# One core, gated cross-attention and mixture-of-experts block: in the attention stage, TensorE's value projection moves ahead of the transposes of the normalized rows, and the router's products behind the next batch's projections

## The chip, the cores and the metric

The kernel runs on one core of a Trainium2 chip (trn2). The metric is the device time of one execution in microseconds, taken as the median of several runs; one further execution was recorded by the hardware profiler.

## What is computed

The input `x` has 32 batches of 128 rows of 256 numbers, and each batch has 128 context rows of the same width. The block is (reference, cut):

```python
x = x + tanh(g_xattn[0]) * attention(layernorm(x), ctx, ctx, w_q, b_q, w_k, b_k, w_v, b_v, w_o, b_o)
x = x + tanh(g_ffn[0]) * moe(layernorm(x), Wg, W1, b1, W2, b2, Ws1, bs1, Ws2, bs2)

# attention: 16 heads of 16; softmax(q k^T / 4) v, then the output projection
# moe, on T = 4096 rows:
logits = x @ Wg                        # 8 experts
probs = softmax(logits)
vals, idx = top_k(probs, 2)
weights = vals / (sum(vals) + 1e-9)
out = sum over the two experts of weight * (silu(x @ W1[e] + b1[e]) @ W2[e] + b2[e])
out = out + 0.1 * (silu(x @ Ws1 + bs1) @ Ws2 + bs2)
```

## The kernel before

There are two stages. The first (`attention`) takes one batch of 128 rows per step, does attention, the second layer norm and the routing, and scatters each row to its two experts' regions in DRAM. The second (`experts`) multiplies blocks of 256 rows with their expert's weights, and then runs the shared expert and the combination. The change lies in the first stage alone.

Every product in that stage is done in halves: a float32 operand is split into a float16 high part and a float16 rest, and the helper `three` issues high x high, high x rest and rest x high as three matmuls (lines 82 to 84). ScalarE makes the high part out of PSUM, VectorE the rest (PSUM minus high part).

The stage is a software pipeline of steps t = -2 to 34, in which each engine runs its own `step(t, par)` in a fixed order written out by hand; engines meet only at semaphores, and each engine does its instructions in order. In step t TensorE does, before the change:

1. the query and key projections of batch t (line 646 with the bias at 647: 4 groups of 7 matmuls, 28 in all, 128 columns each),
2. the transposes of the softmax weights of batch t-1 in four groups (line 623), each waiting for ScalarE's exponentials (line 402),
3. the transposes of the attention output of batch t-2 (line 661) and of the normalized rows and the context of batch t+1 (lines 669 and 671),
4. the output projection of batch t-2 (lines 677 and 678),
5. weights times values for batch t-1 (lines 629 to 631) and scores of batch t (line 695),
6. the rank products of batch t-3 for the routing (lines 705 and 706),
7. the transposes of the normalized rows `xn2` of batch t-2 (line 713), once GpSimd has written these rows,
8. the value projection of batch t+1 (lines 722 and 723: 7 matmuls of 256 columns),
9. the router's products of batch t-2 (line 728: 6 matmuls of 8 columns), once `xnt`, the transposed rows in two halves, is ready.

What hangs on points 7 and 9: VectorE writes the residual row sum `x2` of batch t-2 (line 524) and its statistics (528, 530); GpSimd makes variance, root and normalized rows (342, 344, 354); TensorE transposes them (713); ScalarE writes the high part of `xnt` (444); VectorE writes its rest (555), takes the last of four maxima of the scores of batch t (483), and then starts the routing of batch t-2, which waits for TensorE's router products through the semaphore `lr_mm`:

```python
if routes or places:
    dve.wait_ge(lr_mm, t - 1)
    wait(dve, rexp_ready, t - 3)
    if places:
        dve.tensor_tensor(rowno[:], rank_ps, expert_row[:], ALU.add).then_inc(pos_self, 1)
    if routes:
        dve.tensor_scalar(lr[:], logit_ps, 1 / WSCALE, None, ALU.mult).then_inc(lr_ready, 1)
```

The routing (lines 567 to 613) is a row of small VectorE instructions: positions, logits, their maximum, top two, indices, masks. In the midst of it stand the statistics of the first layer norm of batch t+2 (573, 580), which GpSimd waits for (342 to 361). Behind it stands VectorE's step t+1, which begins with the rests of values, queries and keys (495, 498, 501). ScalarE takes the router's exponentials (450, waiting for VectorE's line 577) between the third and the fourth group of the softmax exponentials (402), and starts its next step (410, 415, 417) only after the fourth. GpSimd scatters the rows of batch t-3 (368) once their positions are there (599).

PSUM is full: the value projection and the output projection share one bank region, so the value projection waits until VectorE has read the output projection (`x2_ready`, line 720); the query and key projections share a bank with the weights-times-values product and wait for VectorE's line 548 (`on_ready`, line 641). The transposes of `xn2`, the router's products and the rank products lie in one bank, in columns of their own. `xnt` and `xn2` have two buffers each.

SyncE issues the stage's loads and stores (rows of `x` and context, expert weights, `x2`, and `xnt` once line 555 has written it); the loads of batch t+2 wait for the transposes at lines 669 and 671.

Of the kernel before, what the change touches and what calls it, by code (L numbers as in the profile page):

```python
# [14 lines left out]
P = 128  # L15
NB = 32
D = 256
KB = D // P
# [22 lines left out]
def live(b, n):  # L41

    return not isinstance(b, int) or 0 <= b < n
# [35 lines left out]
def three(eng, out, stationary, moving, start, stop):  # L79


    eng.matmul(out, stationary[0], moving[0], start=start, stop=False)  # L82
    eng.matmul(out, stationary[0], moving[1], start=False, stop=False)  # L83
    return eng.matmul(out, stationary[1], moving[0], start=False, stop=stop)  # L84
# [56 lines left out]
def attention(nc, v):  # L141
# [3 lines left out]
    ident, ones, zeros, msum = v["ident"], v["ones"], v["zeros"], v["msum"]  # L145
# [4 lines left out]
    with ExitStack() as st:  # L150
        def buf(name, shape, dt=F32):
            return sb(st, name, shape, dt)

        def two(name, shape, dt=F32):
            return [buf(f"{name}{i}", shape, dt) for i in range(2)]

        def hl(name, shape):

            return [buf(f"{name}_{i}", shape, F16) for i in "hl"]
# [3 lines left out]
        wg32, wg_hl = buf("wg32", [P, KB, E]), hl("wg", [P, KB, E])  # L163
# [30 lines left out]
        xn2 = two("xn2", [P, D])  # L194
        xnt = two("xnt", [P, 2, KB, P], F16)
# [18 lines left out]
        xnt_ps = t1[:, 0:D].rearrange("p (n k) -> p n k", n=KB)  # L214
        logit_ps = t1[:, D:D + E]
        rank_ps = t1[:, D + E:D + 2 * E]

        def four(g):
            return ps[:, g, :].rearrange("p (n k) -> p n k", n=4)
# [396 lines left out]
        @block.tensor  # L616
        def _(pe):
            pe.wait_ge(const_ready, 1)

            def turn(b, g, par):  # L620
                pe.wait_ge(p_ready, GRP * b + g + 1)
                for i in range(4):
                    ins = pe.transpose(four(g)[:, i, :], p[par][:, 4 * g + i, :], ident[:])
                ins.then_inc(pt_mm, 1)

            def attend(b, g, par):
                pe.wait_ge(pt_ready, GRP * b + g + 1)
                for i, h in enumerate(heads(g)):
                    pe.matmul(av_ps[:, h, :], pt[g][0][:, i, :], vals[par][0][:, h, :], start=True, stop=False)
                    pe.matmul(av_ps[:, h, 0:DH], pt[g][0][:, i, :], vals[par][1][:, h, :], start=False, stop=False)  # L630
                    ins = pe.matmul(av_ps[:, h, :], pt[g][1][:, i, :], vals[par][0][:, h, :], start=False, stop=True)
                ins.then_inc(av_mm, 1)

            def parts(tiles, *at):
                return [tile[(slice(None), *at)] for tile in tiles]

            def step(t, par):
                b = t
                if live(b, NB):
                    pe.wait_ge(acts_ready, b + 1)  # L640
                    wait(pe, on_ready, b - 1)
                    for n, w in ((0, WQ), (KB, WK)):
                        for d in range(KB):
                            cols = slice(d * P, (d + 1) * P)
                            for k in range(KB):
                                three(pe, qk_ps[:, n + d, :], parts(wa, w, k, cols), parts(acts[par], n + k), k == 0, False)
                            ins = pe.matmul(qk_ps[:, n + d, :], bias[:, w, cols], ones[:], start=False, stop=True)
                    ins.then_inc(qk_mm, 1)
                b = t - 1
                if live(b, NB):  # L650
                    for g in range(GRP):
                        turn(b, g, 1 - par)
                b = t - 2
                if live(b, NB):
                    pe.wait_ge(on_ready, b + 1)
                    if live(t, NB):
                        pe.wait_ge(v_ready, t + 1)
                    else:
                        wait(pe, x2_ready, b)
                    for k in range(KB):  # L660
                        ins = pe.transpose(ot_ps[:, k, :], on[:, k * P:(k + 1) * P], ident[:])
                    ins.then_inc(ot_mm, 1)
                b = t + 1
                if live(b, NB):
                    pe.wait_ge(xn_ready, b + 1)
                    pe.wait_ge(in_loaded[1 - par], 32 * half(b, 1 - par) + 32)
                    wait(pe, acts_ready, b)
                    for k in range(KB):
                        pe.transpose(t0v[:, k, :], xn[1 - par][:, k * P:(k + 1) * P], ident[:])
                    for k in range(KB):  # L670
                        ins = pe.transpose(t0v[:, KB + k, :], cs[1 - par][:, k * P:(k + 1) * P], ident[:])
                    ins.then_inc(acts_mm, 1)
                b = t - 2
                if live(b, NB):
                    pe.wait_ge(ot_ready, b + 1)
                    for k in range(KB):
                        three(pe, o_ps, parts(ot, k), parts(wa, WO, k), k == 0, False)
                    pe.matmul(o_ps, ones[:], bias[:, WO, :], start=False, stop=True).then_inc(oproj_mm, 1)
                for pair in (range(GRP),):
                    b = t - 1  # L680
                    if live(b, NB):
                        if live(t, NB):
                            pe.wait_ge(qk_ready, t + 1)
                        for g in pair:
                            attend(b, g, 1 - par)
                    b = t
                    if live(b, NB):
                        pe.wait_ge(qk_ready, b + 1)

                        wait(pe, pt_ready, GRP * (b - 1) + pair[-1] + 1)  # L690
                        for d in range(KB):
                            for i, j in ((0, 0), (0, 1), (1, 0)):
                                for g in pair:
                                    r = slice(32 * g, 32 * g + 32)
                                    ins = pe.matmul(ps[:, g, D * d:D * d + D], q[par][i][r, d, :],  # L695
                                                    km[par][j][r, d, :, :].rearrange("p i k -> p (i k)"),
                                                    start=(i == j), stop=(i == 1))
                                    if d == KB - 1 and i == 1:
                                        ins.then_inc(s_mm, 1)
                if live(t - 2, NB) or live(t - 3, NB):  # L700
                    wait(pe, lr_ready, t - 2)
                b = t - 3
                if live(b, NB):
                    pe.wait_ge(route_ready, b + 1)
                    pe.matmul(rank_ps, before[:], mask[1 - par][:], start=True, stop=False)
                    ins = pe.matmul(rank_ps, ones[:], msum[1 - par][:], start=False, stop=True)
                    if not live(t - 2, NB):
                        ins.then_inc(lr_mm, 1)
                b = t - 2
                if live(b, NB):  # L710
                    pe.wait_ge(xn2_ready, b + 1)
                    for k in range(KB):
                        ins = pe.transpose(xnt_ps[:, k, :], xn2[par][:, k * P:(k + 1) * P], ident[:])  # L713
                    ins.then_inc(xnt_mm, 1)
                if isinstance(t, int) and t == FIRST + 1:
                    pe.wait_ge(attn_w_ready, 1)
                b = t + 1
                if live(b, NB):
                    pe.wait_ge(acts_ready, b + 1)
                    wait(pe, x2_ready, b - 2)  # L720
                    for k in range(KB):
                        three(pe, v_ps, parts(acts[1 - par], KB + k), parts(wa, WV, k), k == 0, False)
                    pe.matmul(v_ps, ones[:], bias[:, WV, :], start=False, stop=True).then_inc(v_mm, 1)
                b = t - 2
                if live(b, NB):
                    pe.wait_ge(xnt_ready, b + 1)
                    for k in range(KB):
                        ins = three(pe, logit_ps, [xnt[par][:, i, k, :] for i in range(2)], parts(wg_hl, k),
                                    k == 0, k == KB - 1)
                    ins.then_inc(lr_mm, 1)  # L730
            steps(pe, FIRST, LO, HI, LAST, step)


# [458 lines left out]
```

## Time and profile before

| | |
|---|---|
| median of 3 runs | 1176.62 us (1176.41 to 1178.31) |
| the profiled execution's own time | 1177.05 us |
| its span, first to last instruction | 1175.2 us |
| mean granted TensorE clock in it | 0.894 of full |

In the profile PE is TensorE's matmuls, PEld its weight loads, DVE is VectorE, ACT ScalarE, POOL GpSimd and SP SyncE. A time stands in microseconds from the start of the span. Names such as L713 are line numbers of the kernel before. Waits are given as the instruction that waited, the instruction that released it, the sum of the waits, their number and the longest. The granted clock (PEclk) is a share of full speed; 1.00 is 2.4 GHz and 0.50 is 1.2 GHz. In the timeline the second number of a row is the time it took, from its first instruction to the end of its last; matmuls overlap, so their cost is read from start to start. The buffer of `xn2` shares its name with `xn` in the profile's rows, as numbers are left out.

### The profile page before, as it was taken

How to read it: one execution, taken by the hardware profiler on the slowest of the kernel's cores; microseconds unless marked ns; L12 is line 12 of the kernel's file. 1: busy time of each engine (PE TensorE's matmuls, PEld its weight loads, DVE VectorE, ACT ScalarE, POOL GpSimd, SP SyncE). 2: the span in 40 equal slices, each digit the busy share in tenths (PEclk: the TensorE clock that was granted, in tenths of full speed). 3: DMA queues.
4: the chain of work that ended last, by engine and by line, in shares of the span. 5: the costliest groups of instructions: out<-in, count | busy, mean ns of one | idle time of the engine just before them, and what ended most of it. 6: DMA issues, size and time to landing. Idle time of an engine off the chain costs nothing.

```text
span 1175.2 us, 31229 instructions
## 1 busy us (share of the span) xinstructions
PE 950.1 (81%) x10109; PEld 834.2 (71%) x10110; DVE 667.1 (57%) x1475; ACT 637.3 (54%) x1505; POOL 317.4 (27%) x440
## 2 busy tenths in 40 slices
PE   3676667777776666640999999999999998999997
PEld 2566666666565555520898998999899897888886
DVE  4788888888888888843333323323323332455455
ACT  2766666666666666620655555554554553544542
POOL 5234444444444444330000000000000002445443
PEclk9778787777788888855999999999999999999999
DMA  4333222233223222115211111111111112333333
GB/s 137 106 111 98 95 92 84 97 98 98 94 93 98 86 95 96 46 54 184 65 56 45 45 54 46 43 54 53 36 54 54 43 37 89 103 106 124 118 107 100
DMA packets 84089, 96.71 MB, mean 82 GB/s; under 512 B 9416, under 2 KB 77648, under 8 KB 84048
## 3 DMA queue, kind: packets, MB, share of 16 engines
q1 hardware_dynamic: 73296, 75.01, 20.1%
q0 software_dynamic: 6144, 16.79, 4.4%
q10 hardware_dynamic: 4608, 4.37, 1.2%
q8 instruction: 25, 0.41, 0.1%
q14 instruction: 16, 0.13, 0.0%
HBM read 60.74 MB, written 35.39 MB: 82 GB/s over the span
## 4 chain that ended last, share of the span: by engine, by line
PE 43%; DMA 4%; DVE 3%; issue 1%; SPq 1%; ACT 1%; ACTq 1%; POOL 0%; DVEq 0%; POOLq 0%
PE ps L82 14%; PE ps L84 14%; PE ps L83 14%; DMA xg<-xnt_dram 2%; PE ps L1119 1%; DMA out<-og 1%; DMA b_sb<-in_b 1%; DVE og L1083 1%; SPq L882 0%; DVE cg L1080 0%; DVE cg L1075 0%; ACTq L924 0%; SPq L867 0%; ACT a L966 0%; ACT a_h L972 0%
## 5 line engine op out<-in xcount | busy, mean ns | idle before, releaser
L943 ACT ACTIVATE a<-ps,b_sb 128x256 f32<-128x256 f32 x312 | 130.5, 472 | 159.1 <-PE ps L84 156.6
L402 ACT ACTIVATE p<-ps,mx 128x128 f32<-128x128 f32 x512 | 142.9, 390 | 120.0 <-DVE mx L483 120.0
L82 PE MATMUL ps<-xbt_h,w_h 128*128 128x256 f16 x624 | 171.0, 274 | 3.4 <-DVE xbt_l L1035 3.4
L83 PE MATMUL ps<-xbt_l,w_h 128*128 128x256 f16 x624 | 170.9, 274 | 0.0
L84 PE MATMUL ps<-xbt_h,w_l 128*128 128x256 f16 x624 | 170.8, 274 | 0.0
L82 PE MATMUL ps<-w_h,a_h 128*128 x624 | 170.1, 273 | 0.1
L83 PE MATMUL ps<-w_l,a_h 128*128 x624 | 170.1, 273 | 0.0
L84 PE MATMUL ps<-w_h,a_l 128*128 x624 | 170.1, 273 | 0.0
L908 POOL COPY ig<-pos_all 128x1 uint32 (+1 forms) x64 | 8.7, 178 | 515.3 <-DMA ydisp<-og 451.5
L1035 DVE TENSOR_TENSOR xbt_l<-ps,xbt_h 128x512 f16<-128x512 f32 x39 | 27.0, 692 | 207.9 <-ACT xbt_h L948 207.9
L1039 DVE TENSOR_TENSOR a_l<-a,a_h 128x2048 f16<-128x2048 f32 x39 | 89.4, 2293 | 83.8 <-ACT a_h L952 83.8
L713 PE MATMUL ps<-ident,xn 128*128 128x128 f32 x64 | 20.5, 420 | 113.3 <-POOL xn L354 113.3
L342 POOL TENSOR_SCALAR var<-mv 128x1 f32<-128x1 f32 x64 | 40.9, 640 | 246.0 <-DVE mv L530 126.3
L966 ACT ACTIVATE a<-ps,bs_sb 128x256 f32<-128x256 f32 x128 | 53.3, 472 | 96.1 <-PE ps L84 91.4
L713 PEld LDWEIGHTS ps<-ident,xn 128*128 128x128 f32 x64 | 8.6, 190 | 116.4 <-POOL xn L354 116.4
L1058 DVE TENSOR_TENSOR a_l<-a,a_h 128x2048 f16<-128x2048 f32 x16 | 36.7, 2292 | 87.5 <-ACT a_h L972 87.5
L483 DVE TENSOR_REDUCE mx<-ps 128x4 f32<-128x512 f32 x128 | 84.3, 682 | 0.2 <-PE ps L695 0.2
L487 DVE TENSOR_TENSOR pt_l<-ps,pt_h 128x512 f16<-128x512 f32 x128 | 81.9, 683 | 0.3 <-ACT pt_h L394 0.3
L912 POOL DMA_INDIRECT yg<-ydisp,ig x64 | 73.5, 1148 | 24.1 <-issue 14.6
L82 PE MATMUL ps<-xg,ws_h 128*128 128x256 f16 x256 | 70.6, 276 | 11.4 <-DMA xg<-xnt_dram 11.3
L952 ACT ACTIVATE a_h<-a 128x2048 f16<-128x2048 f32 x39 | 74.5, 1911 | 2.6
L368 POOL DMA_INDIRECT xdisp<-xn,pos x64 | 65.4, 1022 | 33.1 <-DVE pos L599 18.5
(193 smaller groups left out, 2894.4 us busy)
## 6 DMA issues: line engine op xcount, KB each, us to landing
stage<-in_w SPq DMA_DIRECT2D x32, 512.0 KB, 3.5
xb<-xdisp SPq DMA_DIRECT2D x39, 256.0 KB, 2.6
ydisp<-og SPq DMA_DIRECT2D x39, 256.0 KB, 2.2
xs<-in_x SPq DMA_DIRECT2D x32, 128.0 KB, 2.1
cs<-in_ctx SPq DMA_DIRECT2D x32, 128.0 KB, 2.1
xr<-in_x SPq DMA_DIRECT2D x32, 128.0 KB, 2.1
x_dram<-x SPq DMA_DIRECT2D x32, 128.0 KB, 3.4
xnt_dram<-xnt SPq DMA_DIRECT2D x32, 128.0 KB, 1.7
```

What stands on the lines that cost most here:

```text
L82: eng.matmul(out, stationary[0], moving[0], start=start, stop=False)
L83: eng.matmul(out, stationary[0], moving[1], start=False, stop=False)
L84: return eng.matmul(out, stationary[1], moving[0], start=False, stop=stop)
L368: pool.indirect_dma_start(out=v["xdisp"], out_offset=bass.IndirectOffsetOnAxis(pos[1 - par][:, k:k + 1], 0), in_=xn2[1 - par][:], in_offse ...
L402: ins = act.activation(p[par][:, n, :], ps[:, g, i * P:(i + 1) * P], ACT.Exp, bias=mx[par][:, n:n + 1])
L483: dve.tensor_reduce(mx[par][:, 4 * g:4 * g + 4], four(g), AX, ALU.max, negate=True).then_inc(smax, 1)
L487: dve.tensor_tensor(pt[g][1][:], four(g), pt[g][0][:], ALU.subtract).then_inc(pt_ready, 1)
L912: pool.indirect_dma_start(out=yg[par][:, k, :], out_offset=None, in_=v["ydisp"], in_offset=bass.IndirectOffsetOnAxis(ig[par][k][:], 0)).th ...
L943: ins = act.activation(a32[:, f * R:(f + 1) * R], h_ps(f), ACT.Silu, scale=1 / WSCALE, bias=b1_sb[:, bass.ds(own_e * FB + f, 1)])
L952: act.activation(a[par][0][:], a32[:], ACT.Copy).then_inc(a_hi, 1)
L966: ins = act.activation(a32[:, f * GB * P:(f + 1) * GB * P], h_ps(f), ACT.Silu, scale=1 / WSCALE, bias=bs1_sb[:, f:f + 1])
L1039: dve.tensor_tensor(a[par][1][:], a32[:], a[par][0][:], ALU.subtract)\
```

## The change

On TensorE's order alone: the transposes of `xn2` (point 7) and the value projection (point 8) change places, and the router's products (point 9) go to the next step, behind the query and key projections of the next batch. There they read the other `xnt` buffer. What each of them computes, waits for and signals stays.

```diff
                                 three(pe, qk_ps[:, n + d, :], parts(wa, w, k, cols), parts(acts[par], n + k), k == 0, False)
                             ins = pe.matmul(qk_ps[:, n + d, :], bias[:, w, cols], ones[:], start=False, stop=True)
                     ins.then_inc(qk_mm, 1)
+                b = t - 3
+                if live(b, NB):
+                    pe.wait_ge(xnt_ready, b + 1)
+                    for k in range(KB):
+                        ins = three(pe, logit_ps, [xnt[1 - par][:, i, k, :] for i in range(2)], parts(wg_hl, k),
+                                    k == 0, k == KB - 1)
+                    ins.then_inc(lr_mm, 1)
                 b = t - 1
                 if live(b, NB):
                     for g in range(GRP):
...
                     ins = pe.matmul(rank_ps, ones[:], msum[1 - par][:], start=False, stop=True)
                     if not live(t - 2, NB):
                         ins.then_inc(lr_mm, 1)
-                b = t - 2
-                if live(b, NB):
-                    pe.wait_ge(xn2_ready, b + 1)
-                    for k in range(KB):
-                        ins = pe.transpose(xnt_ps[:, k, :], xn2[par][:, k * P:(k + 1) * P], ident[:])
-                    ins.then_inc(xnt_mm, 1)
                 if isinstance(t, int) and t == FIRST + 1:
                     pe.wait_ge(attn_w_ready, 1)
                 b = t + 1
...
                     pe.matmul(v_ps, ones[:], bias[:, WV, :], start=False, stop=True).then_inc(v_mm, 1)
                 b = t - 2
                 if live(b, NB):
-                    pe.wait_ge(xnt_ready, b + 1)
+                    pe.wait_ge(xn2_ready, b + 1)
                     for k in range(KB):
-                        ins = three(pe, logit_ps, [xnt[par][:, i, k, :] for i in range(2)], parts(wg_hl, k),
-                                    k == 0, k == KB - 1)
-                    ins.then_inc(lr_mm, 1)
+                        ins = pe.transpose(xnt_ps[:, k, :], xn2[par][:, k * P:(k + 1) * P], ident[:])
+                    ins.then_inc(xnt_mm, 1)
             steps(pe, FIRST, LO, HI, LAST, step)
```

## Rows read from the trace of the kernel before

**Rows 1.** Windows: us, busy time of each engine, PEclk, DMA share, GB/s.

```profile
54.17:498.26 444.09, 312.24 (x4230) 270.54 (x4230) 375.20 (x1067) 289.95 (x869) 198.48 (x227) 0.81 0.29 93
298.91:314.50 15.59, 11.05 (x146) 9.78 (x147) 13.11 (x38) 10.06 (x30) 7.00 (x8) 0.82 0.25 86
314.50:329.76 15.26, 10.44 (x146) 8.86 (x147) 13.01 (x38) 9.99 (x30) 7.00 (x8) 0.84 0.32 100
```

**Rows 2.** Waits from 54 to 500 us: total us, times, longest us.

```profile
PE ps L713 <- POOL xn L354: 106.7, 30, 3.7
...
DVE xnt L555 <- ACT xnt L444: 28.5, 30, 1.1
...
DVE q_l L498 <- ACT km_h L417: 6.8, 14, 1.3
...
DVE rowno L567 <- PE ps L84: 2.7, 14, 0.2
```

**Rows 3.** Timeline of all engines, one step from `x2` to the routing's end.

```profile
309.87 0.48 DVE L524 SCALAR_TENSOR_TENSOR x<-ps,tgate,xr 128x256 f32<-128x256 f32 x1
...
310.61 0.17 PE L706 MATMUL ps<-msum,ones 128*128 128x8 f16 x1
...
313.21 1.24 POOL L354 TENSOR_SCALAR xn<-x,mv,rs 128x256 f32<-128x256 f32 x1 [0.18 <-POOL rs L344]
...
314.50 0.56 PE L713 MATMUL ps<-ident,xn 128*128 128x128 f32 x2 [3.72 <-POOL xn L354]
314.86 0.42 PE L82 MATMUL ps<-wa_h,acts_h 128*128 128x256 f16 x1
...
315.10 0.39 ACT L444 ACTIVATE xnt<-ps 128x256 f16<-128x256 f32 x1 [1.04 <-PE ps L713]
...
315.86 0.68 DVE L483 TENSOR_REDUCE mx<-ps 128x4 f32<-128x512 f32 x1
...
316.14 0.42 PE L723 MATMUL ps<-bias,ones 128*128 128x256 f16 x1
...
316.74 0.17 DVE L567 TENSOR_TENSOR rowno<-ps,expert_row 128x8 f32<-128x8 f32 x1 [0.20 <-PE ps L84]
...
317.78 1.12 ACT L402 ACTIVATE p<-ps,mx 128x128 f32<-128x128 f32 x4
...
319.83 0.16 DVE L613 TENSOR_TENSOR msum<-msum,mask 128x8 f16<-128x8 f16 x1
```

**Rows 4.** Timeline, transposes and routing's start in the step before, and the next step's transposes.

```profile
298.91 0.69 PE L713 MATMUL ps<-ident,xn 128*128 128x128 f32 x2 [3.08 <-POOL xn L354]
...
301.27 0.17 DVE L567 TENSOR_TENSOR rowno<-ps,expert_row 128x8 f32<-128x8 f32 x1
...
329.76 0.69 PE L713 MATMUL ps<-ident,xn 128*128 128x128 f32 x2 [3.73 <-POOL xn L354]
```

**Rows 5.** Timeline of TensorE, matmuls of the query and key projections.

```profile
316.69 0.31 PE L83 MATMUL ps<-acts_l,wa_h 128*128 128x128 f16 x1
...
317.97 0.28 PE L647 MATMUL ps<-ones,bias 128*128 128x128 f16 x1
...
318.15 0.22 PE L83 MATMUL ps<-acts_l,wa_h 128*128 128x128 f16 x1
...
318.82 0.22 PE L647 MATMUL ps<-ones,bias 128*128 128x128 f16 x1
```

**Rows 6.** Windows as in rows 1: TensorE's clock in three stretches of two steps.

```profile
298.91:304.30 5.39, 5.39 (x45) 4.85 (x46) 3.41 (x17) 4.06 (x17) 1.65 (x3) 0.50 0.50 170
310.80:314.50 3.70, 0.00 (x0) 0.00 (x1) 3.56 (x8) 1.14 (x4) 2.92 (x3) 1.00 0.14 44
314.80:318.00 3.20, 3.20 (x29) 2.71 (x27) 1.97 (x9) 2.90 (x12) 0.23 (x1) 0.50 0.47 161
```

**Rows 7.** Timeline, a late step at full clock and without a value projection.

```profile
498.26 0.44 PE L713 MATMUL ps<-ident,xn 128*128 128x128 f32 x2 [2.90 <-POOL xn L354]
...
500.09 0.15 DVE L567 TENSOR_TENSOR rowno<-ps,expert_row 128x8 f32<-128x8 f32 x1
```

## The prediction

> **What bounds the kernel now.** I read the granted clock and the busy times first, then the waits, then one step in the timeline. The stage with the change is the first 520 us of the span; the windows give 444.09 us for the 29 steps from the transposes of batch 0 to those of batch 29, 15.3 us each, with VectorE busy for 375.20 (84%), TensorE for 312.24 (70%), ScalarE for 289.95 [rows 1]. No engine is full, so the bound is a loop of waits, and the question is through which instructions it goes.
>
> The longest wait of TensorE is the one that the change fills: it waits for GpSimd's normalized rows ahead of their transposes, 106.7 us in 30 times [rows 2]. But a wait of an engine that is not on the loop is no loss. The timeline of one step shows the loop: GpSimd's rows end at 314.45, the transposes start at 314.50, ScalarE's high part at 315.10, VectorE's last maximum runs from 315.86 to 316.54, the routing starts at 316.74 and its last instruction at 319.83 [rows 3]. From the routing VectorE goes straight into its next step, and the next transposes come at 329.76 [rows 4], 13.02 us after the routing's start (13.23 in the step before, from 301.27 to 314.50 [rows 3, 4]). In these 13 us VectorE waits little: for ScalarE's `xnt` 28.5 us in 30 times, which lies ahead of the routing, and for the keys 6.8 us in 14 [rows 2]. So a step is two pieces: from the transposes to the routing's start, 2.36 us in one step (298.91 to 301.27) and 2.24 in the next [rows 3, 4], mean 2.30; and 13.1 us of VectorE's own work. What the change does to the first piece, it does to the step.
>
> TensorE's router products are already what ends last there: VectorE waits for them 2.7 us in 14 times, 0.2 at most [rows 2]. There is no slack ahead of them.
>
> **What moves, part by part.**
>
> *The value projection ahead of the transposes.* It waits for `x2`, done by 309.87 + 0.48 = 310.35, while TensorE is at the rank products until 310.61 or so [rows 3]; so it starts at once, in a gap of 3.70 us in which TensorE did nothing at all, at a granted clock of 1.00 [rows 6]. Its 7 matmuls start (316.14 - 314.86) / 6 = 0.213 us apart at half clock [rows 3], 1.49 in all, and about half at full clock, 0.75. The gap covers both; were that cover gone, it would delay the transposes by as much. The transposes wait for GpSimd as before, so their start doesn't move. Who wants the values is ScalarE (line 410), only after its last exponentials [rows 3]. Price 0; and what it frees behind the transposes is worth something only if nothing longer comes in its place.
>
> *The router's products behind the projections of the next batch.* Something longer does come. Between the transposes and the router's products there now stand 28 matmuls of the query and key projections. All that these wait for is there before the transposes end. Their spacing is (317.97 - 316.69) / 12 = 0.107 us at half clock and (318.82 - 318.15) / 12 = 0.056 at full clock [rows 5]: 2.99 us or 1.56 us, where 7 matmuls of 1.49 us stood.
>
> At half clock the routing starts at 2.36 + 2.99 - 1.49 = 3.86 us after the transposes, 1.56 later than the mean now. At full clock: from transposes to the first projection matmul 0.36 (314.50 to 314.86 [rows 3]), less 0.12 as the pair takes 0.44 at full clock and 0.56 there [rows 3, 7], then 1.56, then 0.39 from the place of the eighth matmul (314.86 + 1.49 = 316.35) to the routing's start: 2.19 us, 0.11 earlier than now. VectorE alone could start at 1.83, as in a late step at full clock without a value projection, 498.26 to 500.09 [rows 7]; so TensorE ends last in both.
>
> Behind VectorE's wait stand the whole routing, the statistics for GpSimd's next rows, and its next step. ScalarE waits too: its router exponentials need line 577, and the fourth group of softmax exponentials (317.78 [rows 3]) stands behind them, so the values', queries' and keys' high parts shift alike, and TensorE's last transposes of weights with them. I find nothing in the 13.1 us that would take a shift back, except one: queries and keys are now done 1.5 us or more before ScalarE wants them, so VectorE's wait for the keys, 6.8 / 29 = 0.23 us a step at most, can shrink. Bounds 0 to 0.23; I take 0.1, since part of it is ScalarE's own work.
>
> *The rest.* No DMA is issued elsewhere: SyncE's store of `xnt` waits for line 555, which doesn't move against the transposes; its next loads and GpSimd's scatters come behind the later routing, and GpSimd sits idle for microseconds ahead of each of its pieces. In the last three steps no projections follow, so nothing stands in the way; price 0.
>
> *The clock* decides between the two prices. In the shown pair of steps the clock is 0.50 from the transposes on, through 298.91 to 304.30 and from 314.80 to 318.00; after the 3.70 us gap it falls just as the transposes begin [rows 6]. So now both projections run mostly at half clock. With the value projection in it, the gap before the transposes shrinks from 3.70 to about 2.9 us (2.1 if at half clock), so the fall should come less surely, or somewhat later, within the projections. Against that, TensorE gets a new wait: the last group of exponentials comes later than before, and its transposes with it. I take three kinds of steps in equal numbers: all 28 matmuls at half clock, 3.86 - 2.30 - 0.1 = +1.46 us; half of them, (3.86 + 2.19) / 2 - 2.30 - 0.1 = +0.63; none, 2.19 - 2.30 - 0.1 = -0.21. Mean +0.63 us, and 29 steps (batches 0 to 28) have projections of a next batch: +18.2 us. Against the profiled execution's own 1177.05 us that is 1195.2; the median of the runs is 0.4 lower, so I forecast **1195 us**.
>
> **Rivals.**
>
> *Half clock throughout.* For it: every shown step has it so now, and the later fourth group leaves TensorE idle anew. Against it: the shorter gap. 29 x 1.46 = +42 us: **1219 us**.
>
> *The clock stays up* (the other side). Place: the 28 projection matmuls right behind the transposes; price -0.21 us a step, -6 us in all: **1171 us**. It decides the sign once full-clock steps are more than 1.46 / (1.46 + 0.21) = 87% of all, if the others are at half clock throughout. For it: a gap of 2.90 us ahead of a late pair of transposes left them at full speed, 0.44 us [rows 7]. Against it: a gap of 3.08 us had half clock behind it [rows 4, 6], and the new wait for the fourth group is not in these rows. The Trainium skill (TensorE: Matmul & The Clock Gate, "HAM oscillation — how this bites in real kernels") tells of a kernel that lost its full clock in each tile by waiting and gained when the waits were taken away; by that rule the filled gap keeps the clock, which is this rival, while the trace bears it out only for steps where no other idle time comes in its place.
>
> *TensorE is the bound.* The filled gap is worth its work: 29 x 1.49 = -43 us, **1133 us**. For it: the length of TensorE's wait. Against it: that wait ends with GpSimd's rows, which come no sooner. The Trainium skill (Perfetto Trace Analysis, "Optimization Strategies") says to keep the matmul engine as busy as possible; by it this rival would be the likeliest, but here VectorE's 13.1 us pass at the same pace whatever TensorE does in its gap.
>
> *No effect.* The edit may change TensorE's order without changing what VectorE waits for last, or the later start is taken back behind it, in idle time that I count as VectorE's work: **1177 us**. Against it: VectorE is busy 13.01 of 15.26 us [rows 1], and 0.9 of the rest lies ahead of the routing.
>
> **How the numbers follow.** Chances: mixed clock 0.57, half clock throughout 0.24, no effect 0.05, clock stays up 0.12, TensorE bound 0.02. A measurement of this kernel tells some 0.2% from no change, 2.4 us. Slower is the first two, 0.81; same 0.05; faster 0.14. The mixed case by itself reaches from +0.2 to +1.1 us a step, 1182 to 1208, by how many steps are of each kind. The range takes in most of the second case and the edge of no effect: 1176 to 1216. Outside stay the faster cases, 0.14, and the steps at half clock to the very end, some 0.06.
>
> **What the changed profile would show.** Transposes that start right behind GpSimd's rows as now, and ahead of them a TensorE gap of 2 to 3 us; the routing's start 2.2 to 3.9 us after the transposes, with VectorE's wait for the router's products grown from 2.7 us to 20 us or more; steps of 15.1 to 16.9 us, the length following the clock in the projections; ScalarE's router exponentials late by as much. The forecast is wrong if VectorE doesn't wait there, if the pieces of 13.1 us get shorter by what the first piece gained, or if the clock is 1.00 behind nearly all transposes.

## The result, and the profile after

The changed kernel takes 1194.84 us (median of 4 runs, 1193.60 to 1197.99) against 1176.51 us for the kernel before (4 runs, 1176.34 to 1178.31): a ratio of 1.0156, with a 95% interval of 1.0133 to 1.0179. The change costs 18 us. The profiled execution took 1195.63 us with a span of 1193.9 us. Line numbers are now those of the changed kernel; the transposes of `xn2` are line 729 and the value projection's last matmul is line 724, while VectorE's and ScalarE's lines are as before.

First the windows of the changed kernel: the 29 steps from the transposes of batch 0 to those of batch 29, one long and one short step, and the clock at the places that decide. Columns as in [rows 1].

```profile
54.24:516.55 462.31, 327.26 (x4223) 264.75 (x4223) 374.36 (x1067) 288.75 (x869) 198.81 (x227) 0.81 0.28 89
341.75:358.43 16.68, 13.81 (x147) 11.13 (x147) 13.07 (x38) 9.97 (x30) 7.00 (x8) 0.62 0.24 78
373.93:388.92 14.99, 11.37 (x146) 8.37 (x146) 13.06 (x38) 9.86 (x30) 6.99 (x8) 0.76 0.27 85
341.75:345.50 3.75, 3.75 (x37) 3.69 (x38) 1.23 (x3) 2.45 (x9) 0.00 (x0) 0.50 0.42 148
373.93:376.00 2.07, 2.07 (x37) 2.06 (x38) 1.19 (x3) 1.40 (x6) 0.00 (x0) 1.00 0.46 166
338.81:341.75 2.94, 0.00 (x1) 0.00 (x0) 2.90 (x6) 1.14 (x4) 2.62 (x3) 0.86 0.39 93
```

The 29 steps take 462.31 us where they took 444.09 [rows 1]: 18.2 us more, which is the whole loss. VectorE is busy for as long as before (374.36 against 375.20 us), and so are ScalarE and GpSimd. So what was added is waiting. The two steps differ by 1.7 us, and the clock differs with them: 0.50 from the transposes to the routing's start in the long one, 1.00 in the short one.

Next the waits of the changed kernel from 54 to 520 us (total us, times, longest us).

```profile
PE ps L729 <- POOL xn L354: 60.9, 30, 2.9
...
DVE rowno L567 <- PE ps L84: 29.7, 24, 2.0
PE ps L668 <- DVE vals_l L495: 28.7, 29, 1.4
DVE xnt L555 <- ACT xnt L444: 25.1, 30, 1.1
ACT pexp L450 <- DVE lmax L577: 25.0, 23, 1.7
...
PE ps L623 <- ACT p L402: 14.5, 20, 1.0
...
DVE q_l L498 <- ACT km_h L417: 2.8, 5, 0.6
```

TensorE's wait for GpSimd's rows fell from 106.7 to 60.9 us [rows 2]; the change fills the gap as it says, and the kernel is slower. Nearly all of these 46 us come back as waits of TensorE elsewhere: 28.7 us ahead of the transposes of the attention output (line 668; 1.6 us before) and 14.5 us behind ScalarE for the fourth group of exponentials. VectorE's wait for the router's products grew from 2.7 to 29.7 us. Of that, VectorE's earlier waits give back 3.4 us (`xnt`, 28.5 to 25.1) and 4.0 us (keys, 6.8 to 2.8). ScalarE waits behind VectorE for the router's maximum (25.0 us).

The timeline of the long step (TensorE, ScalarE and VectorE), and of the short one:

```profile
341.75 0.69 PE L729 MATMUL ps<-ident,xn 128*128 128x128 f32 x2 [2.94 <-POOL xn L354]
...
343.43 0.68 DVE L483 TENSOR_REDUCE mx<-ps 128x4 f32<-128x512 f32 x1
...
345.12 0.31 PE L647 MATMUL ps<-ones,bias 128*128 128x128 f16 x1
...
345.61 0.17 DVE L567 TENSOR_TENSOR rowno<-ps,expert_row 128x8 f32<-128x8 f32 x1 [1.50 <-PE ps L84]
...
373.93 0.44 PE L729 MATMUL ps<-ident,xn 128*128 128x128 f32 x2 [1.51 <-POOL xn L354]
...
375.35 0.68 DVE L483 TENSOR_REDUCE mx<-ps 128x4 f32<-128x512 f32 x1
...
376.10 0.17 DVE L567 TENSOR_TENSOR rowno<-ps,expert_row 128x8 f32<-128x8 f32 x1
```

In the long step VectorE is done with its maximum at 343.43 + 0.68 = 344.11 and stands still for 1.50 us, until the last of the 28 projection matmuls (345.12) and the router's products behind it are done; the routing starts 3.86 us after the transposes. In the short one it starts after 2.17 us and VectorE waits next to nothing.

### The profile page after: what moved, and what is told of

It is laid out like the page before. It is cut to its first block, busy times and chain, and to the rows that moved or that the text cites. A ratio compares the mean times of both kernels' runs of the same rounds, so it can differ in the third digit from the quotient of the medians.

```text
span 1193.9 us, 31229 instructions
## 1 busy us (share of the span) xinstructions
PE 968.6 (81%) x10109; PEld 830.5 (70%) x10110; DVE 666.2 (56%) x1475; ACT 635.8 (53%) x1505; POOL 320.4 (27%) x440
## 4 chain that ended last, share of the span: by engine, by line
PE 43%; DMA 4%; DVE 3%; issue 1%; SPq 1%; ACT 1%; ACTq 0%; POOL 0%; DVEq 0%; POOLq 0%
PE ps L82 14%; PE ps L84 14%; PE ps L83 14%; DMA xg<-xnt_dram 2%; PE ps L1119 1%; DMA out<-og 1%; DMA xb<-xdisp 1%; DVE og L1083 1%; SPq L882 0%; DVE cg L1080 0%; DVE cg L1075 0%; SPq L867 0%; ACT a L966 0%; ACT a_h L972 0%; DVE cg L1071 0%
## 5 line engine op out<-in xcount | busy, mean ns | idle before, releaser
L623 PE MATMUL ps<-ident,p 128*128 128x128 f32 x512 | 82.1, 315 | 15.3 <-ACT p L402 14.9
L623 PEld LDWEIGHTS ps<-ident,p 128*128 128x128 f32 x512 | 67.8, 164 | 22.8 <-ACT p L402 22.0
L912 POOL DMA_INDIRECT yg<-ydisp,ig x64 | 76.1, 1188 | 24.1 <-issue 14.6
```

The source lines that it names most:

```text
L912: pool.indirect_dma_start(out=yg[par][:, k, :], out_offset=None, in_=v["ydisp"], in_offset=bass.IndirectOffsetOnAxis(ig[par][k][:], 0)).th ...
```

## The experiments

Each run was timed against the kernel before on the same chip; ratios are to that, with 95% intervals. "Start" is the time from the transposes of `xn2` to the routing's start, "rest" the time from there to the next transposes, as means over batches 1 to 28 of the profiled execution, taken from the starts of the two instructions. Before they are 2.31 and 13.02 us, after the change 3.14 and 12.80. In the kernels with added matmuls the number of added matmuls is a constant in one new line, which moves all line numbers by one.

**The value projection first, alone.** The transposes come behind the value projection, the router's products stay right behind the transposes.

```diff
-                b = t - 2
-                if live(b, NB):
-                    pe.wait_ge(xn2_ready, b + 1)
-                    ... transposes of xn2
                 b = t + 1
                 ... value projection
+                b = t - 2
+                if live(b, NB):
+                    pe.wait_ge(xn2_ready, b + 1)
+                    ... transposes of xn2
                 b = t - 2
                 ... router's products, unchanged
```

> Of the change only its first half: the value projection goes ahead of the transposes; the router's products stay in the same step, right behind the transposes. Theory (the loss is the 28 projection matmuls ahead of the router's products, and the value projection ahead of the transposes is free): transposes start as before, the router's products wait for xnt alone and the routing starts 1.85 to 2.05 us after the transposes in place of 2.3, so some 0.3 us a step less, about 1168 us. Rival (the value projection ahead of the transposes costs, by holding them up or by lowering the clock): slower than 1177 us, near 1185 if it carries half of the loss.

Measured: 1179.10 us, ratio 1.0014 (0.9998 to 1.0030). The rival's 1185 us is out: in sum the value projection's place costs next to nothing. But the forecast of 1168 us was wrong too. The start came down to 2.00 us as expected, and the rest grew to 13.45. The waits of this kernel from 54 to 502 us show where:

```profile
PE ps L82 <- DVE xnt L555: 29.4, 29, 1.1
...
DVE top L587 <- ACT pexp L450: 15.6, 29, 0.9
...
ACT ot_h L427 <- PE ps L661: 10.0, 17, 1.1
ACT q_h L415 <- PE ps L647: 9.7, 24, 0.6
DVE q_l L498 <- ACT km_h L417: 6.6, 15, 0.9
...
DVE ot_l L511 <- ACT ot_h L427: 5.2, 11, 0.9
```

and three of the same waits in the kernel before, from 54 to 500 us:

```profile
DVE top L587 <- ACT pexp L450: 9.2, 29, 0.6
...
ACT q_h L415 <- PE ps L647: 5.8, 15, 0.6
...
ACT ot_h L427 <- PE ps L661: 1.8, 8, 0.3
```

ScalarE waits longer for TensorE's projections (9.7 us against 5.8) and for its transposes of the attention output (10.0 against 1.8). Behind it VectorE has a new wait for the attention output's high part (5.2 us), and its wait for the keys stays as it was (6.6 against 6.8). So with an earlier routing, TensorE's own run behind the transposes ends last: it stands still until `xnt` is there (29.4 us), and does projections and transposes after that. VectorE's wait for the router's exponentials grew as well, from 9.2 to 15.6 us. That goes with the early routing, not with TensorE's late run: it is 15.5 us too in the kernel before with its gap filled (below), whose rest did not grow.

**The router's products late, alone.** They go behind the next batch's projections as in the change; the value projection stays behind the transposes.

```diff
                     ins.then_inc(qk_mm, 1)
+                b = t - 3
+                ... router's products, as in the change
...
                 ... transposes of xn2, value projection, unchanged
-                b = t - 2
-                ... router's products
```

> Of the change only its second half: the router's products go behind the next batch's query and key projections, while the value projection stays between the transposes and them. 35 matmuls then stand between transposes and router's products, 7 of 256 columns and 28 of 128. Theory: the routing starts 1.56 us (all 28 at full clock) to 2.99 us (half clock) later than before, so 1177 + 29 x 1.5 to 2.9 less some 6 us for keys done early: 1215 to 1255 us, the middle 1235. Rival (the loss comes from the value projection's place, and the router's place is hidden): within 5 us of 1177.

Measured: 1241.68 us, ratio 1.0547 (1.0529 to 1.0564); start 4.72, rest 12.78. VectorE's wait for the router's products in this kernel (54 to 562 us):

```profile
DVE rowno L567 <- PE ps L84: 70.6, 28, 3.1
```

The loss is this half's: 64 us alone, of which moving the value projection out of the way saves 46 again. The rival is out.

**The router's products between queries and keys.** As the change, but only 14 matmuls stand ahead of them.

```diff
                     for n, w in ((0, WQ), (KB, WK)):
                         ... the two groups of 7 matmuls
+                        if n == 0 and live(t - 3, NB):
+                            pe.wait_ge(xnt_ready, t - 2)
+                            for k in range(KB):
+                                lg = three(pe, logit_ps, [xnt[1 - par][:, i, k, :] for i in range(2)], parts(wg_hl, k),
+                                           k == 0, k == KB - 1)
+                            lg.then_inc(lr_mm, 1)
...
                 b = t - 3
-                if live(b, NB):
+                if live(b, NB) and not live(t, NB):
                     ... router's products, now only where no projections follow
```

> The change, but with the router's products between the 14 query matmuls and the 14 key matmuls. Theory (the price is the matmuls between transposes and router's products): at full clock 0.78 us of them, then xnt's readiness ends last and the routing starts some 1.9 us after the transposes; at half clock 1.49 us, as with the value projection before, 2.36 us. Keys are still done early (0.1 to 0.2 us a step back). So 1165 to 1177 us, about 1171. Rival (the loss is in anything that lets the router's products cross into the next step, or in the clock alone): stays near 1195 us.

Measured: 1169.01 us, ratio 0.9933 (0.9910 to 0.9956); start 2.17, rest 12.90. With 14 matmuls fewer in between, the same crossing into the next step is a gain. So the price is the work between transposes and router's products, not the crossing. This order also has what the first of these runs lacked: the query projections run while `xnt` is being made, and TensorE waits for it 3.2 us in place of 29.4.

**The change with its gap filled.** 18 added matmuls a step ahead of the transposes; nothing reads their result.

```diff
                 b = t - 2
                 if live(b, NB):
+                    for _ in range(FILL):
+                        pe.matmul(t1[:, 272:512], ones[:], wa[0][:, WQ, 0, 0:240], start=True, stop=True)
+                b = t - 2
+                if live(b, NB):
                     pe.wait_ge(xn2_ready, b + 1)
```

> The changed kernel with 18 more matmuls of 240 columns a step between the value projection and the transposes, into PSUM columns that nothing reads (0.1 us each at full clock, 0.2 at half). Theory (the size of the loss is set by the clock in the 28 projection matmuls): with the gap filled the clock stays at 1.00 behind the transposes in most steps, the routing starts about 2.17 us after them, and the time falls from 1195 to 1168 to 1178 us. Rival (the clock has no part, the order alone costs): stays at 1193 to 1197, or rises where the added matmuls hold up the transposes.

Measured: 1174.95 us, ratio 0.9982 (0.9973 to 0.9992). The same instruction in two kernels: duration in ns (least, median, most) of the transposes of `xn2` in the changed kernel,

```profile
L729 PE MATMUL ps<-ident,xn x64: 272/328/477, 54.2 to 539.2; 128*128 128x128 f32 x64
```

and with the gap filled:

```profile
L734 PE MATMUL ps<-ident,xn x64: 272/273/333, 54.2 to 519.4; 128*128 128x128 f32 x64
```

At half clock these take 477 ns at most, at full clock 272. With the gap filled nearly all run at full clock, the start is 2.11 to 2.18 us in every step, mean 2.14, and 20 us of the 1195 are gone. The order is the same, so those 20 us are the clock's part, less what the added matmuls cost. That cost keeps this kernel from the 1168 of the lower bound: in every second step the transposes come late, and their mean delay behind GpSimd's rows rose from 0.05 to 0.40 us.

**The kernel before with its gap filled** by 20 such matmuls (same edit, ahead of the transposes in the order before).

> The kernel before with 20 more matmuls of 240 columns a step between the rank products and the transposes, into PSUM columns that nothing reads. Theory (the half clock behind the transposes costs the kernel before as well): clock 1.00 behind the transposes, the routing starts 1.95 us after them in place of 2.3, some 10 us less, of which added matmuls at half clock take up to 6 back by holding up the transposes: 1166 to 1179, about 1172 us. Rival (the clock matters only for the changed order): 1177 us or slower.

Measured: 1166.18 us, ratio 0.9911 (0.9895 to 0.9928); start 1.91, rest 13.03. This is at the low end of the forecast, since no transposes were held up (mean delay 0.05 us). The half clock behind the gap cost the kernel before 10 us as well. It did so in two ways. In 14 of 30 steps VectorE waited for the router's products; in most others it did not wait, but its own chain was late. The step at 298.91 in the kernel before shows this:

```profile
299.83 0.38 ACT L444 ACTIVATE xnt<-ps 128x256 f16<-128x256 f32 x1 [1.35 <-PE ps L713]
...
300.58 0.68 DVE L483 TENSOR_REDUCE mx<-ps 128x4 f32<-128x512 f32 x1
```

ScalarE's high part starts 0.92 us behind the start of the transposes, which ran at half clock. At full clock it starts 0.48 us (late step before) to 0.67 us (short step of the changed kernel) behind them.

**ScalarE's router exponentials behind the fourth group**, in the changed kernel.

```diff
                 for g in range(1, GRP):
-                    b = t - 2
-                    if live(b, NB) and g == GRP - 1:
-                        ... router exponentials
                     if live(t, NB):
                         expo(t, par, g)
+                b = t - 2
+                if live(b, NB):
+                    ... router exponentials
```

> The changed kernel with ScalarE's router exponentials behind the fourth group of softmax exponentials, so that this group no longer waits for the router's products. Theory (the shift goes through VectorE, which waits itself): nothing gained, and a little lost in steps where the router's products come early, 1194 to 1203 us. Rival (the shift goes through ScalarE's late fourth group and its late values, queries and keys): 1180 us or faster.

Measured: 1198.88 us, ratio 1.0192 (1.0175 to 1.0209). TensorE's wait for the fourth group fell from 14.5 to 2.7 us, and nothing is gained: VectorE waits for the router's products as long as in the changed kernel (29.9 us against 29.7), and behind the late starts the rest is 12.8 to 13.0 us as there. The shift goes through VectorE; ScalarE's lateness in the changed kernel is a consequence. What this kernel loses, it loses behind the early starts, where the router's exponentials now come late (VectorE's wait for them is 16.4 us against 8.0).

**The value projection first, with the gap filled** by 14 added matmuls.

> The value projection ahead of the transposes alone, as in the first of these runs, and 14 more matmuls of 240 columns a step between them, into PSUM columns that nothing reads. That run started the routing 0.3 us earlier and lost 0.43 us a step behind it. Theory (there TensorE at half clock ends last: queries and keys, and the transposes of the attention output, come late): with the clock up, the routing starts 1.83 us after the transposes and 13.0 us follow as in the kernel before, so 1160 to 1170 us. Rival (the 0.43 us is the order's own, whatever the clock): 1172 us or slower.

Measured: 1174.23 us, ratio 0.9973 (0.9961 to 0.9985): over the forecast, and by its number on the rival's side. The start fell to 1.91 us, but the rest is 13.30 in the mean. Windows of one ordinary and one long step, and of ScalarE's stretch in the long one (columns as in [rows 1]):

```profile
235.03:250.07 15.04, 10.46 (x162) 8.81 (x161) 12.80 (x38) 9.92 (x30) 6.99 (x8) 1.00 0.27 89
250.07:266.33 16.26, 13.08 (x161) 11.72 (x161) 13.09 (x38) 10.18 (x30) 7.00 (x8) 0.79 0.29 93
...
250.97:254.30 3.33, 2.62 (x28) 2.54 (x29) 2.54 (x14) 3.33 (x15) 1.13 (x3) 0.51 0.37 115
```

and ScalarE's copy of the transposed attention output in that long step, from the timeline:

```profile
258.54 0.38 ACT L428 ACTIVATE ot_h<-ps 128x256 f16<-128x256 f32 x1 [0.95 <-PE ps L662]
```

Where the clock is 1.00 throughout, this order takes 15.04 us a step with a rest of 13.2. In 6 of the 28 steps the clock of the first 3 us behind the transposes is only 0.66 to 0.68, and the rest is 14.4 to 14.5; in the one shown, ScalarE waits for TensorE's transposes. (One early step, at 0.68 too, keeps a rest of 12.86.) So the steps bear out the mechanism named for the first run, since the long rests come with the low clock; what failed is that 14 added matmuls ahead of the transposes keep the clock beyond them in this order.

**Between queries and keys, with the gap filled** by 14 added matmuls.

> The router's products between query and key matmuls, as in the third of these runs (1169 us), and 14 more matmuls of 240 columns a step between the value projection and the transposes, into PSUM columns that nothing reads. Theory (the clock's part of that order is its half-clock steps with a start at 2.36 to 2.41 us in place of 1.83): 0.3 us a step less, less 0.1 to 0.2 where added matmuls hold up the transposes: 1160 to 1167 us. Rival (the clock is not kept by 14, or the transposes are held up by as much): 1167 us or slower.

Measured: 1175.87 us, ratio 0.9995 (0.9986 to 1.0005): the rival's side. The start is 1.89 us, as wanted, but in every second step the transposes come late. One such step in the timeline of GpSimd and TensorE:

```profile
324.91 1.24 POOL L355 TENSOR_SCALAR xn<-x,mv,rs 128x256 f32<-128x256 f32 x1 [0.18 <-POOL rs L345]
```

```profile
325.12 1.96 PE L735 MATMUL ps<-wa_h,ones 128*128 128x240 f16 x14
...
326.91 0.38 PE L740 MATMUL ps<-ident,xn 128*128 128x128 f32 x2
```

GpSimd's rows end at 324.91 + 1.24 = 326.15, the transposes start at 326.91. The added matmuls began only 1.03 us before GpSimd was done, and took 0.128 us each (326.91 - 325.12, by 14) against some 0.2 at half clock (an estimate: 240/256 of the value projection's 0.213 there). So part of the lateness comes from TensorE's earlier work in that step and not from the added matmuls' own pace, which I had blamed when I wrote the next forecast.

**The same with 8 added matmuls.**

> The router's products between query and key matmuls, with 8 added matmuls of 240 columns a step in place of 14. With 14 the transposes came 0.76 us late in every second step, where value projection and added matmuls ran at half clock (1.49 + 14 x 0.2 = 4.3 us in a gap of 3.7). Theory (that lateness is all that 14 lost against the forecast): 8 fit at half clock too (1.49 + 1.6 = 3.1), no transposes are late, and if the clock is kept the routing starts 1.83 to 1.96 us after them: 1160 to 1166 us. Rival (8 leave idle time enough that the clock falls again): like the order without added matmuls, 1167 to 1171 us.

Measured: 1165.84 us, ratio 0.9912 (0.9899 to 0.9926), at the upper end of the forecast; start 1.99, rest 12.97, mean delay of the transposes 0.06 us. In 3 of the 28 steps the start is still 2.40 or 2.41. It ties with the kernel before and 20 added matmuls. Both beat the kernel before by 10 us and the changed kernel by 29.

**The kernel before with 14 added matmuls.**

> The kernel before with 14 added matmuls of 240 columns a step ahead of the transposes in place of 20 (1166 us with 20). 14 fit the gap of 3.7 us at half clock as well (2.8). Theory (what the added matmuls give is the clock behind the transposes): if 14 keep it, again 1164 to 1169 us; if they keep it in part of the steps, in between, up to 1177. Rival (with 20 it was something else than the clock): a time that doesn't go with the share of half clock behind the transposes.

Measured: 1171.66 us, ratio 0.9953 (0.9941 to 0.9965); start 1.99, rest 13.04. The time lies between that without added matmuls and that with 20, as the theory has it if 14 keep the clock in part of the steps. The median duration of its transposes lies between too: 421 ns before, 328 ns here, 300 ns with 20.

## Why the prediction was right or wrong

*What bounds the stage.* Right: a loop through VectorE, with the router's products on it. TensorE's longest wait became 46 us shorter and the time 18 us longer. The short step falls outside two of the signs named for the profile: TensorE's gap ahead of the transposes is 1.51 us, not 2 to 3, and the step takes 14.99 us, not 15.1 or more.

*Value projection at no price.* Right in sum: alone it moves the time by 0.14% with an interval that holds zero, and the transposes start 0.05 us behind GpSimd's rows as before. That it would be worth something if nothing longer stood in its place, as the text said, was too simple: the first experiment took 0.31 us from the start and lost 0.43 in the rest, where TensorE's run ended last.

*Router's products behind 28 matmuls.* Right in mechanism and in both ends: 3.86 us forecast at half clock, 3.86 in the long step; 2.19 at full clock, 2.17 in the short one. Two remarks of the working hold only in part. That TensorE's products already ended last in the kernel before is so in 14 of 30 steps. And VectorE alone isn't ready at 1.83 in every step: in the kernel before with its gap filled, the starts are 1.83 and 2.02 in turn. So at full clock the products cost the short step 0.15 us.

*How often which clock.* The forecast took thirds, a mean of +0.73 us in the start. Of the 28 steps, 12 had a start of 3.59 us or more, 8 were between 2.85 and 3.3, and 8 below 2.5; the mean is +0.83. So the slow steps were under-counted. The filled gap confirms that the clock makes the difference.

*What comes back.* The forecast took 0.1 us a step, with a bound of 0.23 from VectorE's wait for the keys; the rest fell by 0.22, nearly all of the bound (over the stage 4.0 us in the wait for the keys and 1.2 in that for the router's exponentials). This term was mis-sized, by about as much as the one above and the other way: 0.83 - 0.22 = 0.61 us a step against 0.73 - 0.1 = 0.63. That the total came within 0.2 us of the forecast owes something to these two cancelling.

*The clock that stays up*, as a rival with 1171 us: it didn't come, but the kernel with the filled gap shows that its working was sound, 1175 us with some steps held up. The rule of the Trainium skill that it stood on (TensorE: Matmul & The Clock Gate, "HAM oscillation — how this bites in real kernels") agrees with the runs in part: with 18 added matmuls in the gap the clock stayed up behind the transposes, as the starts of 2.11 to 2.18 us show. The value projection alone left an idle time of 1.51 us in the short step and 2.94 in the long one, with new waits elsewhere, and the clock still fell in most steps: in 20 of 28 the granted clock of the first 3 us behind the transposes was below 1.00.

## What to carry to other kernels

Work moved into an engine's long wait gains only what it takes off the loop that sets the step; find the instruction that the bounding engine waits for last, and count the work that an edit puts ahead of it. When a short product has a long chain behind it, as a router's has, issue it as soon as its operand is there and split the longer work around it; 14 matmuls ahead of it gained here and 28 lost. Where TensorE's clock falls in a gap, price the work behind the gap at both levels.

## What was not expected of the hardware

Work that nobody reads made the kernel faster. 20 added matmuls in each step, in a gap in which TensorE waited, took 10 us from the kernel before, and 18 took 20 us from the changed one. It has a narrow range: 14 gave 5 us in the kernel before, and in the order with the router's products between queries and keys 8 gave 3 us while 14 lost 7, with transposes that came late.
